# A decoder layer on one core: the running sum of the softmax denominator starts with its second tile instead of with a copy of its first

## The diff under test

The stage `begin`, in which VectorE copies the first `probs` tile of head 0 to `running_sum`, is taken out, with its entry in the list of signals and in the order of the work. The addition of step 1 now reads the tile of step 0 from its `probs` buffer in SBUF where it read `running_sum` in PSUM; its other operand is the tile of step 1, also in SBUF, and its result still goes to `running_sum` in PSUM. It waits for the last addition of the unit before where it waited for `begin`. The additions of steps 2 to 7, and GpSimd's, are as they were. ScalarE waited already for the addition of step 1 before it wrote over the `probs` buffer of step 0, and still does.

```diff
@@ -105,7 +105,7 @@
-    "begin": {"prob_sum0": 1}, "add": {"prob_sum0": 1, "prob_sum1": 1},
+    "add": {"prob_sum0": 1, "prob_sum1": 1},
@@ -526,7 +526,8 @@
             plan.put("attend", u, kt)
             if kt == KT - 1:
                 plan.put("raw_out", u)
-            plan.put("add" if kt else "begin", *((u, kt) if kt else (u,)))
+            if kt:
+                plan.put("add", u, kt)
@@ -1482,22 +1483,18 @@
-            def begin(u):
-                dve.wait_ge(*after("exp", "scores", u, 0))
-                dve.wait_ge(*after("prob_sum0", "add", u - 1, KT - 1))
-                vector.tensor_copy(running_sum[:, :], prob_slot(u, 0, 0)).then_inc(S["prob_sum0"])
-
             def add(u, kt):
                 probabilities = prob_slot(u, kt, 0)
                 dve.wait_ge(*after("exp", "scores", u, kt))
+                so_far = running_sum[:, :] if kt > 1 else prob_slot(u, 0, 0)
                 total = running_sum[:, :] if kt < KT - 1 else prob_sum[0][:, :]
                 if kt == 1:
-                    dve.wait_ge(*after("prob_sum0", "begin", u))
+                    dve.wait_ge(*after("prob_sum0", "add", u - 1, KT - 1))
                 else:
                     dve.wait_ge(*after("prob_sum0", "add", u, kt - 1))
                 if kt == KT - 1:
                     dve.wait_ge(*after("sums", "sums", u - 1))
-                vector.tensor_tensor(total, running_sum[:, :], probabilities, ALU.add).then_inc(S["prob_sum0"])
+                vector.tensor_tensor(total, so_far, probabilities, ALU.add).then_inc(S["prob_sum0"])
```

More of the change, by code:

```diff
@@ L1721, in _ @@
                 "split_q": split_q, "split_v": split_v, "softplus": softplus, "scale_q": scale_q, "v_split": v_split,
-                "q_split": q_split, "max_s": max_s, "begin": begin, "add": add, "bq2": bq2_, "mask": mask,
+                "q_split": q_split, "max_s": max_s, "add": add, "bq2": bq2_, "mask": mask,
                 "v2_block": v2_block_, "sigs_a": sigs_a, "sigs_b": sigs_b, "x1": x1, "stats": stats,
```

## The computation

```python
    def _L0_attn_ref(hidden_states, scaling, qkv_w, qkv_b, o_w, o_b):
...
        scores = jnp.einsum('bqhd,bkhd->bhqk', xq, xk)
        probs = jax.nn.softmax(scores.astype(jnp.float32), axis=-1).astype(xq.dtype)
        out = jnp.einsum('bhqk,bkhd->bqhd', probs, xv)
...
    x = x + _L0_attn_ref(_layernorm(x, axis=-1), L0_attn_scaling, L0_attn_qkv_w, L0_attn_qkv_b, L0_attn_o_w, L0_attn_o_b)
```

## Baseline

| | |
|---|---|
| time, median of 3 runs (lowest to highest) | 1975.65 us (1973.16 to 1978.8) |
| the profiled execution: its own time, span in the trace | 1975.65 us, 1973.9 us |
| TensorE matmuls busy | 1800.2 us (91%) |
| ScalarE busy | 1166.8 us (59%) |
| VectorE busy | 1148.6 us (58%) |
| GpSimd busy | 993.5 us (50%) |
| stretch 440 to 680 us: TensorE, VectorE, ScalarE, GpSimd busy | 229.59, 143.27, 154.00, 127.73 us of 240 |
| granted TensorE clock in that stretch | 1.00 |

### Its profile

How to read it: one execution, slowest core, us unless ns; L and a number is a source line. 1 busy time by engine, 2 the same in 40 slices (tenths; PEclk the granted TensorE clock), 3 DMA queues, 4 the chain that set the end, 5 groups by cost and what they waited for, 6 DMA issues and landing times. The chain is left out here.

```text
span 1973.9 us, 27872 instructions
## 1 busy us (share of the span) xinstructions
PE 1800.2 (91%) x9300; PEld 878.2 (44%) x9300; DVE 1148.6 (58%) x2685; ACT 1166.8 (59%) x1571; POOL 993.5 (50%) x1010
## 2 busy tenths in 40 slices
PE   4999999899999889999999989989999999999962
PEld 2544454454644445454544435445464434444441
DVE  5365546566376665747457565756637565666454
ACT  3457756657466655666566665665746665667532
POOL 3344545546545554545644544554554455546623
PEclk7899999999999999999999999999999999999985
DMA  5200000100200000010200000010010000000000
GB/s 156 44 12 1 1 12 1 22 12 12 54 12 1 1 22 1 1 33 1 65 12 1 1 1 22 1 22 12 12 44 1 1 1 23 1 1 1 22 0 11
DMA packets 96607, 32.33 MB, mean 16 GB/s; under 512 B 76304, under 2 KB 90704, under 8 KB 96464
## 3 DMA queue, kind: packets, MB, share of 16 engines
q1 hardware_dynamic: 96464, 30.56, 7.4%
HBM read 13.48 MB, written 4.19 MB: 9 GB/s over the span
## 5 line engine op out<-in xcount | busy, mean ns | idle before, releaser
L1236 ACT ACTIVATE probs<-key_scores 128x1024 f32<-128x1024 f32 x512 | 524.5, 1024 | 510.8 <-PE key_scores L968 403.6
L988 PE MATMUL attended<-probs,v_all 128*64 128x512 f32 x2048 | 564.8, 624 | 0.1
L1802 POOL TENSOR_TENSOR prob_sum<-prob_sum,probs 128x512 f32<-128x512 f32 x384 | 493.2, 1284 | 129.0 <-ACT probs L1236 98.7
L1480 DVE CUSTOM_DVE_ANT_0 relu<-max_scores,relu 128x512 f32<-128x512 f32 x512 | 332.9, 688 | 371.2 <-PE max_scores L946 370.3
L968 PE MATMUL key_scores<-q_high,k_chain 64*128 64x512 f32 x2048 | 463.4, 449 | 34.5 <-ACT probs L1236 33.2
L968 PEld LDWEIGHTS key_scores<-q_high,k_chain 64*128 64x128 f32 x2048 | 194.2, 186 | 482.3 <-issue 245.0
L1227 ACT ACTIVATE relu<-max_scores 128x1024 f32<-128x1024 f32 x256 | 261.3, 1021 | 35.0 <-PE max_scores L946 34.7
L1500 DVE TENSOR_TENSOR running_sum<-running_sum,probs 128x512 f32<-128x512 f32 x384 | 266.4, 694 | 15.3 <-ACT probs L1236 6.3
L946 PE MATMUL max_scores<-k_max,q_high 64*128 64x512 f32 x1024 | 216.6, 419 | 46.4 <-DVE row_max L1480 39.5
L1798 POOL TENSOR_TENSOR prob_sum<-probs 128x512 f32<-128x512 f32 x64 | 82.2, 1284 | 262.8 <-PE misc L998 245.6
L968 PE MATMUL key_scores<-q_low,k_chain 64*128 64x512 f32 x1024 | 205.2, 397 | 0.0
(11 more groups left out here) (422 smaller groups left out, 2059.7 us busy)
## 6 DMA issues: line engine op xcount, KB each, us to landing
k_chain<-k_chain SPq DMA_DIRECT2D x32, 256.0 KB, 3.7
shift_row<-row_max SPq DMA_DIRECT2D x512, 0.5 KB, 2.0
buf_a<-in_x SPq DMA_DIRECT2D x8, 512.0 KB, 4.0
k_max<-k_max SPq DMA_DIRECT2D x16, 256.0 KB, 3.4
x_in<-in_x SPq DMA_DIRECT2D x7, 512.0 KB, 4.0
out_x<-buf_b SPq DMA_DIRECT2D x7, 512.0 KB, 2.9
heads_out<-in_qkv_wT SPq DMA_DIRECT2D x1, 1536.0 KB, 8.3
wo<-in_o_wT SPq DMA_DIRECT2D x1, 1024.0 KB, 6.8
```

What stands on the lines that cost most here:

```text
L988: tensor.matmul(attended[head * HD:(head + 1) * HD, :], v_all[:, kt, g * HD:(g + 1) * HD], prob_slot(u, kt, head), start=kt == 0, stop=kt ...
L1236: scalar.activation(probs[(u * KT + kt) % len(probs)][:, :, :], key_scores[:, :, :], ACT.Exp).then_inc(S["exp"])
L1480: vector.tensor_tensor_reduce(out=relu[:, head, :], in0=max_scores[:, head, :], in1=relu[:, head, :], scale=1.0, scalar=-3.4e38, op0=ALU.a ...
L1802: gpsimd.tensor_tensor(prob_sum[1][:, :], prob_sum[1][:, :], probabilities, ALU.add).then_inc(S["prob_sum1"])
```

## Expected

The prediction took TensorE to bound the kernel. Of about 10 us at most from the removed copies, about half was to remain after the stretched additions: 1975.6 - 5 = 1971 us, range 1961 to 1981.

## Measured

Change in run time: +0.85%.

| | before | after |
|---|---|---|
| time, median (lowest to highest) | 1976.43 us (1973.16 to 1978.8), 4 runs | 1994.18 us (1988.17 to 1996.49), 4 runs |
| profiled execution: own time, span | 1975.65, 1973.9 us | 1990.71, 1988.6 us |
| VectorE busy | 1148.6 us | 1156.8 us |
| GpSimd busy | 993.5 us | 1010.9 us |
| TensorE busy, mean granted clock | 1800.2 us, 0.960 | 1806.5 us, 0.955 |

The kernel became slower: the ratio of the times is 1.0085, with a 95% interval of 1.0057 to 1.0111. VectorE lost 64 copies of 43.9 us and is still busy 8.2 us longer. Of the 14.7 us by which the span grew, TensorE was idle for 8.4 us and busy for 6.3 us, with the same 9300 products. The granted clock is lower in other executions too: its mean is 0.955 over seven executions of the changed kernel and 0.959 over nineteen of the kernel before.

What follows compares the result with a forecast made beforehand.

Steps and rivals of the forecast that it cites:

- TensorE bounds the kernel, and VectorE is felt only where its work piles up, at the row maxima: TensorE's matmuls fill 229.59 of 240 us; VectorE, busy 143.27 us of it, matters only at the row-maximum products.
- The removed copies bring about 10 us at most, half of it in the time: Ahead of row_max: some 14 of 58 waits shrink by 0.69 us, about 10 us at most; about half remains.
- the row "92.9 us, 58 times": Profile row for the row-maximum products' waits for row_max, taken as 58 waits, 92.9 us in all.
- The addition meets GpSimd's and is stretched: Addition of step 1, now with both operands in SBUF, starts during GpSimd's (418.43 beside 418.25 us) and is stretched.
- It will take 1.0 to 1.5 us and give back 0.35 to 0.8 of the 0.69 us saved: Addition of step 1: 0.69 us grows to 1.0 to 1.5, giving back 0.35 to 0.8 us a step later.
- a gain of 0 to 20: VectorE's net gain over the whole kernel, copies removed against the stretched additions: some 0 to 20 us.
- the way to a slower kernel: Collision delays release of probs buffers; step 3's exponential 0.2 us later in each of 64 units; 1986 us; chance slower 0.17.

## Afterwards

### Why the prediction was wrong

I forecast 1971 us, slightly faster; the kernel took 1994.18 us, a ratio of 1.0085 to the kernel before. The main cause: the first addition of each unit, with both operands in SBUF, is held until GpSimd's addition ends, which in 45 of the 64 units starts 0.17 to 0.18 us ahead of it. It takes 1.50 us at the mean in place of 0.69, so VectorE ends it late, by about 1 us in 49 of the 64 units, and TensorE gets its work late. With the copy kept and only that operand moved to SBUF, the kernel took 1991.18 us (ratio 1.0078, 1.0063 to 1.0093); with the copy gone and the operand left in PSUM, 1974.72 us (0.9992, 0.9977 to 1.0007).

The step that failed is that the sum had no term for a result that VectorE delivers late. One by one:

- **TensorE bounds the kernel, and VectorE is felt only where its work piles up, at the row maxima.** The first half held: TensorE was busy 91% of the span in both kernels. The second half was the error behind the missing term. One microsecond more of VectorE's work ahead of the first addition, put there by two plain copies with no collision, brought 1999.38 us (1.0122, 1.0102 to 1.0142). So VectorE's place at this point of the unit is on TensorE's path, though it is busy only 58% of the span. In the changed kernel it shows at the products of the scores, which waited for exponentials 38 times, 40.0 us, in place of 24 times, 33.2 us.
- **The removed copies bring about 10 us at most, half of it in the time.** I read the row "92.9 us, 58 times" as that many waits of TensorE, but it counts each wait twice, for the product and for its weight load. The products alone waited 27 times, 39.5 us. A quarter of 27 waits, each shorter by 0.69 us, is some 5 us at most (an estimate from that row). When only the copy was taken out, these waits fell by 3.7 us, to 35.8, and the time by 1.2 us, not to be told from none, and by 4.5 us at most. In that trace TensorE's products were busy 4.5 us longer, at a mean granted clock of 0.957 in place of 0.960; over nineteen executions of the kernel before the clock varies from 0.955 to 0.964, so whether that follows from the change is open.
- **The addition meets GpSimd's and is stretched.** Right, and read from the right rows: the two overlapped in the trace before, and other VectorE operations with two SBUF operands were stretched there beside GpSimd. The Trainium skill states it on the page "SBUF — State Buffer", section "SBUF: two separate sides": VectorE with two SBUF inputs and GpSimd reading SBUF take the shared ports as a lock for a whole instruction, and the later one waits for all of the earlier. The trace agrees: all 59 additions that began inside a GpSimd instruction ended 0.55 to 0.56 us after its end, wherever they began in it, and GpSimd's next one took 1.61 us in place of 1.28.
- **It will take 1.0 to 1.5 us and give back 0.35 to 0.8 of the 0.69 us saved.** The mean was 1.50 us, at the upper end, and 49 of 64 took 1.6 us or more. I sized it by other 128x512 operations of the trace before (0.68, 1.05 and 1.45 us). Ten of those 14 met a GpSimd instruction, but began 0.37 to 1.00 us behind its start; here the head start is 0.18 us, as the trace of the kernel before showed, so more of GpSimd's 1.28 us was still to come. The addition takes 0.81 us more at the mean, above the copy's 0.69. My own bounds allowed that: 0.69 less 0.8 us, 64 times, is a loss of 7 us of VectorE's time, where I wrote a gain of 0 to 20. VectorE was busy 8.2 us longer.
- **Lateness was named only as the way to a slower kernel.** I set VectorE's busy time against VectorE's busy time, and kept the rest as a rival: the exponential of step 3 comes 0.2 us later in each unit, 1986 us (0.2 us times 64 would be 1988). That happened: this exponential came 0.36 to 0.42 us later in about half of the units, 10.0 us later in all, and the exponentials' waits for the running sum rose from 20.5 us (9 times) to 46.1 us (38 times), for either of the two sums from 48.6 to 61.4 us. The rival was the likeliest case, not the exception, and even it was too low.
- **The release of the buffers was not the only way.** With a fourth `probs` buffer the exponentials' waits for VectorE fell to 0.3 us, and the change still cost 14.4 us (1989.51 against 1975.14 us). Holding VectorE late with four buffers, without any collision, cost about as much (1993.84 us). There TensorE's products waited 46.6 us for the row maxima in place of 40.4; VectorE makes these behind the late addition in its list. With three buffers that wait hardly grew, from 39.5 to 40.2 us, but it had been 35.8 us with the copy gone and no collision. In one unit it grew from 1.47 to 2.46 us, after which the clock was granted at 0.50 and four products took 1.67 us in place of 1.08.

Open is how the loss divides between the waits and the slower clock. In the profiled pair TensorE was idle 8.4 us longer and busy 6.3 us longer with the same products, and the mean granted clock was 0.955 over seven executions with the change against 0.959 over nineteen without it, 0.956 over four with the copy kept and only the operand moved. What lowers it was not tried by itself. Whether GpSimd's being held adds to the loss was not tried by itself either. It isn't needed for it, and it can't be much: the loss per microsecond by which the addition ends late is some 24 us with the collision and without it (an estimate: 17.8 us for 0.73 us late, 25.5 us for 1.05 us).

### What to carry to other kernels

Before an operand of VectorE is moved from PSUM to SBUF, look at what GpSimd runs at that moment. If both engines are freed by related events, they meet in nearly every round, and the later one pays what is left of the other's instruction: here 0.97 us of an instruction of 1.28 us. Price it by the head start that the trace shows, not by an average over other operations. Price the removed work by what waits for its engine at that point, and count each wait once: a row that adds products and their weight loads shows it twice. Here 0.69 us saved in each unit was worth 1.2 us in all at best guess. An addition that ended 0.7 to 1.05 us later at the mean, with a buffer's release and the row maxima behind it, cost 15 to 25 us.

### What the runs showed of the hardware

A VectorE addition of 128x512 float32 takes the same 0.69 us with one operand in PSUM or, where no GpSimd instruction had more than 0.05 us left to run, with both in SBUF (5 of the 64 took 0.69 to 0.70 us). The other 59 ended 0.55 to 0.56 us after the GpSimd instruction inside which they began, and the median over all 64 was 1.66 us. It goes both ways: where VectorE's addition began 0.12 us ahead of GpSimd's, in two units, VectorE's took 0.69 us and GpSimd's 1.70 us in place of 1.28. A copy from SBUF to PSUM on VectorE did not collide: in the kernel with the two added copies one of 0.69 us ran inside a GpSimd addition of 1.29 us, and neither was stretched; all 64 of these copies took 0.69 us.
